# A graph layer's last segment sums: two blocks of sources in each operation in place of one

## The edit

Each operation of the late sums takes two neighbouring blocks: one key, one one-hot matrix (12 tiles), one split of each part, one merge and one add for 256 nodes; the 12 matrix products write two halves of one bank of PSUM. The two loads of a pair raise one semaphore. `key` subtracts the first node of each block through a tile of constants. A pair is worked on every second slice; the norms and products stay one step a slice. The tables of the second layer are loaded at other places in the queue. The destinations are loaded into `low_all` itself, which ScalarE then turns into f32 in place, in place of a tile of their own.

```diff
+        PAIRS_LATE = LATE // PAIR
...
-        dst_i = sb("dst_i", COLS, I32)
-        back = sb("back", [P, PARTS, BACKS, SUM_TILES, ROW])
...
-        key = sb("key", [P, 2, SUM_TILES], BF16)
-        nodes = sb("nodes", [P, P, SUM_TILES], BF16)
-        in_node = sb("in_node", [P, 2, P, SUM_TILES], BF16)
-        total = sb("total", [P, MW])
+        dst_i = c["low_all"][:].bitcast(I32)
+        back = sb("back", [P, PARTS, BACKS, PAIR, SUM_TILES, ROW])
...
+        key = sb("key", [P, 2, PAIR, SUM_TILES], BF16)
+        first_node = sb("first_node", [P, PAIR, SUM_TILES])
+        nodes = sb("nodes", [P, P, PAIR * SUM_TILES], BF16)
+        in_node = sb("in_node", [P, 2, P, PAIR * SUM_TILES], BF16)
+        total = sb("total", [P, PAIR, MW])
...
-            for i in range(BACKS, LATE):
+            for i in range(BACKS, PAIRS_LATE):
                 load(i)
-                if i in (3, 5, 7, 9):
-                    own = slice((i - 3) // 2 * BLOCKS // 4, (i - 1) // 2 * BLOCKS // 4)
+                if i < BACKS + 4:
+                    own = slice((i - BACKS) * BLOCKS // 4, (i - BACKS + 1) * BLOCKS // 4)
                     sp.dma_start(x[:, own, :], t["x"][:, own, :]).then_inc(nodes_in, 16)
-                if i % 4 == 0 and i // 4 <= len(tables_in):
-                    dst, whole, n = tables_in[i // 4 - 1]
+                if i % 2 == 0 and 4 <= i // 2 < 4 + len(tables_in):
+                    dst, whole, n = tables_in[i // 2 - 4]
...
-                for k in range(SUM_TILES):
-                    last = pe.matmul(ps_sum[i % 2][:, 0:PARTS * MW].rearrange("p (r f) -> p r f", r=PARTS), in_node[:, i % 2, :, k],
-                                     halves[:, :, i % BACKS, k, 0:MW, 1], start=(k == 0), stop=(k == SUM_TILES - 1))
+                for h in range(PAIR):
+                    for k in range(SUM_TILES):
+                        last = pe.matmul(ps_sum[i % 2][:, h * PARTS * MW:(h + 1) * PARTS * MW].rearrange("p (r f) -> p r f", r=PARTS),
+                                         in_node[:, i % 2, :, h * SUM_TILES + k],
+                                         halves[:, :, i % BACKS, h * SUM_TILES + k, 0:MW, 1], start=(k == 0), stop=(k == SUM_TILES - 1))
...
-                v.tensor_scalar(key[:, i % 2, :], back[:, 0, i % BACKS, :, MW], float(b * P), None, ALU.subtract).then_inc(key_ready, 1)
+                v.scalar_tensor_tensor(key[:, i % 2, :, :], back[:, 0, i % BACKS, :, :, MW], float(b * P), first_node[:],
+                                       ALU.subtract, ALU.subtract).then_inc(key_ready, 1)
...
             for s in range(LAST_SLICE):
-                if s + 1 < LATE:
-                    find(s + 1)
-                    rests(s + 1)
-                if s < LATE:
-                    merge(s)
+                if s % PAIR == 0 and s + PAIR < LATE:
+                    find(s // PAIR + 1)
+                    rests(s // PAIR + 1)
+                if s % PAIR == 1 and s < LATE:
+                    merge(s // PAIR)
                 if at(s, 16):
                     norm(at(s, 16)[0], 8)
                 if at(s, 8, 8):
                     norm(*at(s, 8, 8))
-                if s < LATE:
-                    add(s)
+                if s % PAIR == 1 and s < LATE:
+                    add(s // PAIR)
```

More of the change, by code:

```diff
@@ L1591, in layer0_sums_and_nodes @@
         rel_i = sb("rel_i", COLS, I32)
-        dst_i = sb("dst_i", COLS, I32)
-        back = sb("back", [P, PARTS, BACKS, SUM_TILES, ROW])
-        halves = back[:].bitcast(BF16).rearrange("p r u a (f h) -> p r u a f h", h=2)
-        key = sb("key", [P, 2, SUM_TILES], BF16)
-        nodes = sb("nodes", [P, P, SUM_TILES], BF16)
-        in_node = sb("in_node", [P, 2, P, SUM_TILES], BF16)
-        total = sb("total", [P, MW])
+        dst_i = c["low_all"][:].bitcast(I32)
+        back = sb("back", [P, PARTS, BACKS, PAIR, SUM_TILES, ROW])
+        halves = back[:].bitcast(BF16).rearrange("p r u h a (f x) -> p r u (h a) f x", x=2)
+        rows = back[:].rearrange("p r u h a f -> p r u (h a) f")
+        key = sb("key", [P, 2, PAIR, SUM_TILES], BF16)
[3 more added lines that the diff above has]
+        total = sb("total", [P, PAIR, MW])
         y = sb("y", WIDE)
@@ L1648, in load @@
             def load(i):
-                n = BEGUN + i
                 if i >= BACKS:
@@ L1652, in load @@
                     sp.wait_ge(key_ready, i - BACKS + 1)
-                start = sp.value_load(c["first_row_i"][0:1, n:n + 1], min_val=0, max_val=SORTED_ROWS - CAP)
-                sp.dma_start(back[:, 0, i % BACKS, :, :].rearrange("p a f -> p (a f)"),
-                             t["sorted_rows"][bass.DynSlice(start, CAP), :].rearrange("(p a) f -> p (a f)", p=P)).then_inc(back_in[i % BACKS], 16)
+                for h in range(PAIR):
+                    n = BEGUN + i * PAIR + h
+                    start = sp.value_load(c["first_row_i"][0:1, n:n + 1], min_val=0, max_val=SORTED_ROWS - CAP)
+                    sp.dma_start(back[:, 0, i % BACKS, h, :, :].rearrange("p a f -> p (a f)"),
+                                 t["sorted_rows"][bass.DynSlice(start, CAP), :].rearrange("(p a) f -> p (a f)", p=P)).then_inc(back_in[i % BACKS], 16)
             for i in range(BACKS):
@@ L1777, in pe_all @@
                     pe.wait_ge(c["wb_done"], 32)
-                if s < LATE:
-                    sums(s)
+                if s % PAIR == 0 and s < LATE:
+                    sums(s // PAIR)
                 if at(s, 17, 2):
@@ L1798, in find @@
             def find(i):
-                b = (BEGUN + i) % BINS
-                v.wait_ge(back_in[i % BACKS], i // BACKS * 16 + 16)
+                b = (BEGUN + i * PAIR) % BINS
+                v.wait_ge(back_in[i % BACKS], i // BACKS * (16 * PAIR) + 16 * PAIR)
                 if i >= 2:
                     v.wait_ge(sum_ready, i - 1)
-                v.tensor_scalar(key[:, i % 2, :], back[:, 0, i % BACKS, :, MW], float(b * P), None, ALU.subtract).then_inc(key_ready, 1)
+                v.scalar_tensor_tensor(key[:, i % 2, :, :], back[:, 0, i % BACKS, :, :, MW], float(b * P), first_node[:],
+                                       ALU.subtract, ALU.subtract).then_inc(key_ready, 1)
                 v.wait_ge(key_ready, i + 1)
-                v.tensor_tensor(in_node[:, i % 2, :, :], key[:, i % 2, :].unsqueeze(1).broadcast_to([P, P, SUM_TILES]), nodes[:],
-                                ALU.is_equal).then_inc(node_ready, 1)
+                v.tensor_tensor(in_node[:, i % 2, :, :], key[:, i % 2, :, :].rearrange("p h a -> p (h a)").unsqueeze(1)
+                                .broadcast_to([P, P, PAIR * SUM_TILES]), nodes[:], ALU.is_equal).then_inc(node_ready, 1)
             def rests(i):
                 u = i % BACKS
-                v.tensor_tensor(back[:, 1, u, :, 0:MW], back[:, 0, u, :, 0:MW], halves[:, 0, u, :, 0:MW, 1], ALU.subtract).then_inc(first_rest, 1)
+                v.tensor_tensor(rows[:, 1, u, :, 0:MW], rows[:, 0, u, :, 0:MW], halves[:, 0, u, :, 0:MW, 1], ALU.subtract).then_inc(first_rest, 1)
                 v.wait_ge(first_rest, i + 1)
-                v.tensor_tensor(back[:, 2, u, :, 0:MW], back[:, 1, u, :, 0:MW], halves[:, 1, u, :, 0:MW, 1], ALU.subtract).then_inc(rest_ready, 1)
+                v.tensor_tensor(rows[:, 2, u, :, 0:MW], rows[:, 1, u, :, 0:MW], halves[:, 1, u, :, 0:MW, 1], ALU.subtract).then_inc(rest_ready, 1)
             def merge(i):
@@ L1817, in merge @@
                     v.wait_ge(added, i)
-                v.tensor_reduce(total[:], ps_sum[i % 2][:, 0:PARTS * MW].rearrange("p (r f) -> p f r", r=PARTS), AX.X, ALU.add)\
+                v.tensor_reduce(total[:], ps_sum[i % 2][:, 0:PAIR * PARTS * MW].rearrange("p (h r f) -> p h f r", h=PAIR, r=PARTS), AX.X, ALU.add)\
                  .then_inc(merged, 1)
             def add(i):
-                b = (BEGUN + i) % BINS
+                b = (BEGUN + i * PAIR) % BINS
                 v.wait_ge(merged, i + 1)
-                v.tensor_tensor(c["agg0"][:, b, :], c["agg0"][:, b, :], total[:], ALU.add).then_inc(added, 1)
+                v.tensor_tensor(c["agg0"][:, b:b + PAIR, :], c["agg0"][:, b:b + PAIR, :], total[:], ALU.add).then_inc(added, 1)
             def norm(j, i):
@@ L1834, in norm @@
                 if i == 0:
-                    v.wait_ge(added, min(LEFT + (j + 1) * NORM_TILES, LATE))
+                    v.wait_ge(added, min(LEFT + (j + 1) * NORM_TILES, LATE) // PAIR)
                     if j == 0:
@@ L1869, in norm @@
                     v.wait_ge(x1_ready, j + 1)
-            then(v.tensor_copy(nodes[:], c["iota_rowf"][:].unsqueeze(2).broadcast_to([P, P, SUM_TILES])))
+            for h in range(PAIR):
+                st.then(v.memset(first_node[:, h, :], float(h * P)))
+            then(v.tensor_copy(nodes[:], c["iota_rowf"][:].unsqueeze(2).broadcast_to([P, P, PAIR * SUM_TILES])))
             find(0)
```

## The computation

```python
msg = gate * h[dst] * (cw * mj)[:, None]
agg = jax.ops.segment_sum(msg, src, num_segments=N)
tot = jax.ops.segment_sum(mj, src, num_segments=N)
agg = agg / jnp.clip(tot, 1e-08, None)[:, None]
x = h + agg
...
x = layernorm(x) * gamma + beta
```

## The kernel as it stood

| | before |
|---|---|
| median of 3 runs | 8737.74 us |
| profiled execution, its own time | 8737.26 us |
| span in the profile | 8735.5 us |
| GpSimd busy, whole span | 6154.9 us (70%) |
| VectorE busy, whole span | 5212.7 us (60%) |
| first key of the stage (L1803) starts | 4300.5 us |
| first and last start of a norm (L1838, 13 of them, eight slices apart) | 4323.7 and 4601.0 us |
| last add of the stage (L1824) starts | 4591.98 us |
| the next stage's first operation on VectorE | 4650.15 us |
| VectorE waiting for rows loaded, at L1803 | 3.2 us in 4 waits |
| TensorE's weight load at L1745 waiting for `in_node`, 4400 to 4550 us | 15.2 us in 12 waits |

### Its profile

One profiled execution on the slowest core, in us unless ns is written; L12 is line 12 of the kernel. 1 busy time (PEld: TensorE's weight loads), 2 busy tenths in 40 slices (PEclk: granted clock), 3 DMA queues, 4 the chain that ended last, 5 costly groups with the idle time before them and its releaser, 6 DMA issues. The chain is left out here.

```text
span 8735.5 us, 174636 instructions
## 1 busy us (share of the span) xinstructions
PE 5362.3 (61%) x49446; PEld 4612.0 (53%) x49446; DVE 5212.7 (60%) x10808; ACT 3710.9 (42%) x7236; POOL 6154.9 (70%) x6475
## 2 busy tenths in 40 slices
PE   4667999889999988889684333333333333333332
PEld 3556777777777777777563333333333333333332
DVE  7767889888888888888793333322333332223333
ACT  4888888888888888888351000000000000000000
POOL 1777777777777777777405777777777777777775
PEclk9888888998888889898696555555555555555555
DMA  5434555555555555555341111111111111111111
GB/s 158 113 106 126 137 140 140 137 137 139 140 139 137 139 139 138 139 137 138 104 137 43 20 20 20 20 20 20 20 20 20 20 20 20 20 20 20 20 20 27
DMA packets 627943, 704.25 MB, mean 81 GB/s; under 512 B 205891, under 2 KB 484571, under 8 KB 627099
## 3 DMA queue, kind: packets, MB, share of 16 engines
q1 hardware_dynamic: 407163, 518.76, 23.1%
q0 software_dynamic: 206848, 162.58, 9.3%
q10 hardware_dynamic: 13728, 20.45, 0.7%
HBM read 585.67 MB, written 115.51 MB: 80 GB/s over the span
## 5 line engine op out<-in xcount | busy, mean ns | idle before, releaser
L2208 POOL DMA_INDIRECT e_rows_of<-h_rows,e_turn_row x3232 | 3049.6, 944 | 1333.6 <-issue 893.7
L876 POOL DMA_INDIRECT sorted_rows<-e_row,e_place x3232 | 3095.2, 958 | 1169.2 <-issue 966.4
L2258 PE MATMUL e_ps_sum<-e_rows_of,e_same 128*128 128x48 f32 x6464 | 1463.5, 414 | 2591.3 <-DMA e_rows_of<-h_rows,e_turn_row 2591.3
L2258 PEld LDWEIGHTS e_ps_sum<-e_rows_of,e_same 128*128 128x128 f32 x6464 | 1408.8, 330 | 2646.0 <-issue 2646.0
L2281 DVE SCALAR_TENSOR_TENSOR agg<-e_ps_sum,in_first,agg 128x48 f32 x404 | 108.0, 267 | 2828.4 <-PE e_ps_sum L2258 2828.4
L2238 ACT ACTIVATE e_turn_row<-row_all 128x8 int32 x400 | 83.4, 208 | 3913.3 <-DMA e_rows_of<-h_rows,e_turn_row 3913.3
L2291 DVE TENSOR_SCALAR e_same<-e_ps_iota,low_all,norm_all 128x128 f32<-128x128 f32 x3232 | 1063.0, 400 | 0.0
L975 PE MATMUL e_ps_emb<-e_back,e_in_node 128*128 128x49 f32 x8400 | 1013.0, 278 | 20.4 <-DVE e_in_node L1054 18.0
L888 ACT ACTIVATE e_ps_gate<-e_ps_gate,e_cw_adapt,cw_all 128x48 f32<-128x48 f32 x3232 | 943.3, 372 | 138.3 <-DVE e_cw_adapt L1041 134.9
L975 PEld LDWEIGHTS e_ps_emb<-e_back,e_in_node 128*128 128x128 f32 x8400 | 980.5, 194 | 25.3 <-issue 25.2
L948 PE MATMUL e_ps_gate<-w2b,silu 113*128 113x96 f32 x3232 | 559.4, 329 | 441.6 <-DVE e_row L1048 408.4
(11 more groups left out here) (209 smaller groups left out, 7248.2 us busy)
## 6 DMA issues: line engine op xcount, KB each, us to landing
e_ids<-ids SPq DMA_DIRECT2D x808, 256.0 KB
e_back<-sorted_rows SPq DMA_DIRECT2D x700, 150.0 KB
e_attr<-in_attr SPq DMA_DIRECT2D x808, 80.0 KB
e_ids<-ids SPq DMA_DIRECT2D x404, 128.0 KB
sorted_rows<-e_row,e_place POOLq DMA_INDIRECT x3232
e_rows_of<-h_rows,e_turn_row POOLq DMA_INDIRECT x3232, 2.4
e_window<-window_rows SPq DMA_DIRECT2D x404, 60.8 KB
h_rows<-s_h ACTq DMA_DIRECT2D x26, 768.0 KB, 3.8
```

The lines of the kernel that those rows point to most:

```text
L876: nc.gpsimd.indirect_dma_start(t["sorted_rows"], bass.IndirectOffsetOnAxis(ap=place[tt.u][:, k:k + 1], axis=0), row[:, tt.u, k, :], None). ...
L2208: nc.gpsimd.indirect_dma_start(rows_of[:, s, k, :], None, t["h2"], bass.IndirectOffsetOnAxis(ap=turn_row[s][:, k:k + 1], axis=0)).then_inc ...
L2258: last = pe.matmul(ps_sum[u % 2][:, 0:H], same[:, u % 2, k, :], rows_of[:, u, k, :], start=(k == 0), stop=(k == TILES - 1))
```

## On the chip

New time over old: 0.9981, so close to no change.

| | before | after |
|---|---|---|
| median | 8736.06 us (16 runs, 8733.25 to 8741.88) | 8719.15 us (16 runs, 8716.29 to 8720.55) |
| span of the profiled execution | 8735.5 us | 8717.4 us |
| start of the stage's first key to the end of its last add | 4300.51 to 4592.18 us, 291.7 us | 4301.23 to 4574.31 us, 273.1 us |
| first to thirteenth norm, 12 distances | 4323.7 to 4601.0 us, 277.3 us | 4322.6 to 4582.8 us, 260.2 us |
| next stage's first operation on VectorE | 4650.15 us | 4632.61 us |

The ratio is 0.9981, 95% interval 0.9974 to 0.9988: 17 us less, 0.19%. All of it is in the stage that was changed: the next stage starts 17.5 us earlier.

A forecast was written before the change was run, and what follows sets the result against it. VectorE was taken to bound the late-sums stage, busy 47.73 of 50 us. Saving 32 us of fixed cost, less some 4 us for TensorE's waits and about 1 us for loads, gave 27 us less: 8711 us, between 8699 and 8723.

The forecast's parts named there:

- the fall by over 0.2%: Whole kernel: the outcome faster by over 0.2%, chance 0.82, beside 0.15 within 0.2% and 0.03 slower.
- The saving: Late sums on VectorE: 0.64 us of fixed cost a block, saved 50 times, 32 us.
- what is given back: Late-sums stage: some 4 us from TensorE's waits for ScalarE and the norms, about 1 us from the loads.
- VectorE's fixed cost: VectorE, late sums: of 1.89 us a block, 1.25 us is streaming and stays, 0.64 us is fixed cost.
- the forecast's 1.06 ns an element: VectorE: streaming time of one f32 element, from the durations of 49 and 294 elements (0.20 and 0.46 us).
- the step that failed: Late-sums stage: TensorE takes part of the saving back, some 4 us, and the loads about 1 us more.
- its 2.44 us a slice: TensorE's busy time in a slice of 2.89 us, 42.28/50 of it, with the same products after the change.
- VectorE's 2.57: VectorE's slice in the late sums would shrink from 2.89 to 2.57 us.
- the loads 1 us: First 16 slices: loads become the next limit, 940 KB a pair while the nodes are loaded, about 1 us more.
- TensorE's waits for the norms: Late-sums stage: with VectorE's slice shorter, these and TensorE's waits for ScalarE begin to show, some 4 us together.
- The strongest way to slower: Loads: 20 pairs each wait 2.5 us for their 300 KB, 50 us, kernel 8756 us; slower given 0.03.
- 16 slices as holding sums only: Start of the late-sums stage: only sums run in the first 16 slices, where the loads become the next limit.

## Review

### Why the prediction was right on what is saved and too large in its size

The forecast was 8711 us, 27 us less than 8737.74; measured were 8719.15, 17 us less than 8736.06 in its own session. That is inside the range of 8699 to 8723, but 0.19%, a hair short of the fall by over 0.2% that was given 0.82. The saving was forecast well; what is given back was forecast at 5 us and came to some 15, and only the width of the range took that in.

**What was gained: VectorE's fixed cost, as forecast.** Two blocks in one operation stream the same elements and save the fixed part of six operations for every second block; the forecast took 0.64 us a pair, 32 us, from the starts and durations of one block. Read in the same way after the change, it is 0.65 us. With rests, merge and add of VectorE done block by block again and all else left in pairs, the kernel took 8740.6 us beside 8738.1 of the kernel before, so nothing was left of the gain. With the operations in pairs and the waits covered, it took 8703.1 us, 35 us less than the kernel before, and the thirteen norms lay 246.5 us apart, 30.8 less than the 277.3 before, where 46 pairs at 0.64 us make 29. A rest of 294 elements started 0.38 us behind the operation ahead where it did not wait for it, 0.31 us of that streaming (at the forecast's 1.06 ns an element) and 0.07 us fixed; where it waited, 0.49 us behind, so that 0.18 us were fixed. The Trainium skill ("Vector Engine (DVE) Microarchitecture Reference", section "Measured stream behaviour on trn2") gives 1.04 ns per column and about 75 ns per instruction after overlap; the trace agrees for the operations that don't wait.

**What was given back: the step that failed.** The forecast let TensorE take back some 4 us, because its 2.44 us a slice came near VectorE's 2.57, gave the loads 1 us, and put VectorE's own waits for ScalarE at nothing. TensorE did not become the limit: VectorE never waited for its sums, and with the rests moved a slice took 246.5 / 96 = 2.57 us, the forecast's own figure, with the same products. The main cause of the shortfall is the wait for ScalarE's square, which the change laid bare: a pair is worked on in every second slice, so between the centering of a norm and the sum of its squares only a merge of 0.46 us was left, where a whole block's work of over 1.7 us had stood before. VectorE then waited 9.9 us at the first and 2.4 us at the second of these sums, 12.3 us in 11 norms, where it had waited nothing. Moving the two rests of the next pair into the odd slice, with no operation added or taken away, brought 8703.1 us (ratio to the kernel before 0.9961, interval 0.9947 to 0.9975; after the change 0.9981, 0.9974 to 0.9988). The intervals just meet; what decides is the trace, where the waits are gone and the norms lie 13.7 us closer together. Leaving ScalarE's squares out altogether gave 8706.6 us and the same distance, 245.8 us.

**TensorE's share in it.** Half of the wait was the square's place behind three copies in ScalarE's order: put ahead of them, it cost 6.2 us less, and the kernel took 8713.7 us. These 6.2 us came from five norms alone, in which the copies were late because TensorE, after waiting 2.4 us for the norm ahead, ran part of its products at half clock (a granted clock of 0.77 in 7.5 us ahead of the sum; 1.00 in the four norms between, where VectorE waited 0.2 us). The forecast had said that TensorE's waits for the norms would begin to show, at some 4 us. They did show and they did cost time, but by way of the clock and ScalarE's queue and not through TensorE's busy time, so that the sizes are alike is chance. That the clock made the copies late is read from the trace; no run changed the clock alone.

**The error in the reasoning.** VectorE's time was summed as if its operations were one heap, with the idle time of 5% left as it was. The rows read ahead of the run held what was needed: the merge and the norm's step stood behind the rests in the slice, and the diff took find and rests out of every odd slice, in which the norm's waiting steps lie. A count of what stands between each signal sent and its answer, before and after, would have shown it.

**The loads.** The strongest way to slower, pairs waiting for their rows, did not come: VectorE waited 3.2 us for the rows of its first key, as it had waited 3.2 us in four waits before, and for no rows behind it. The first norm waited 3.2 us for the nodes, which now arrive later against the faster sums, and the first key started 1.0 us later, counted from the last operation of the stage ahead (10.6 us where it was 9.7). Of the waits before, 1.5 us behind the first key are gone. The forecast gave the loads 1 us; by these numbers they cost some 3, an estimate. It also took 16 slices as holding sums only; VectorE's first norm starts in the ninth.

**The destinations** that are now masked and turned into f32 in the tile they are loaded into cost what they did in a tile of their own: 1.83 us for the mask and 2.90 us for the conversion after, 1.84 and 2.90 before.

### What to carry to other kernels

Merging the operations of a saturated engine saves the fixed cost of each that goes, and that can be read from starts and durations of a few rows. But those operations may also be the cover under which another engine's answer comes back: when work is regrouped, list for every wait what stands between the question and the answer, and spread the larger pieces so that each wait keeps enough in front of it. A short engine queue is part of that trip: what is asked for urgently should not stand behind copies that can wait.

### What the runs showed that was not expected

With the squares left out, the kernel took 8706.6 us, no less than the 8703.1 us with the squares kept and covered, though ScalarE had 26 operations of 0.52 us fewer: on an engine that is 55% busy (27.70 of 50 us, with the rests moved) work that is covered costs nothing here. And TensorE's busy time rose from 42.28 to 44.44 of 50 us after the change, with 304 matmuls in the stretch where there were 291; its granted clock in that stretch was 0.93, where it had been 1.00 before and was 1.00 with the rests moved. Its waits had changed their place: before, it waited 4.5 us of these 50 for the one-hot matrix and 0.5 for the norms, after the change nothing for the one-hot matrix and 7.1 us for the norms, up to 2.4 us at a time. VectorE, which set the pace, did not wait for TensorE's sums, and yet it paid for the lower clock: where the clock fell, ScalarE's square came late and VectorE waited 1.44 us for it, and where it did not, 0.21 us.
